# Value projection: the bias added by VectorE in PSUM in place of a TensorE step with a block of ones

### What is the reference?

```python
# B=4 batches, S=512 tokens, HID=512; 16 query heads of 128 in pairs, 8 key/value heads in pairs
qkv = hidden @ Wqkv_w.T + Wqkv_b
q, k, v = split(qkv)                        # v: B x S x 4 groups x 256
p1 = softmax(causal(q[..., 0] @ k[..., 0].T * scale))
p2 = softmax(causal(q[..., 1] @ k[..., 1].T * scale))
o = (p1 - lam * p2) @ v                     # then RMS norm, out_w, out_b
x = layernorm(x + attention)
x = layernorm(x + gated_selective_scan(ctx, x))   # 16 states per channel, 512 channels
x = layernorm(x + routed_experts(x))
```

### What does the change do?

The block of ones and the two rows (high and low part) of the bias are gone, and with them the matmul that put the bias into the bank ahead of a value block, four loads' splitting by ScalarE and VectorE, and the three preparing instructions of VectorE. The bias of a group is now loaded over all 128 partitions, in two buffers. Once TensorE has done a value block, VectorE adds the bias to the bank in place; ScalarE waits for that before it writes the high part. In VectorE's order the addition stands right before `proj_low` for c = 7, and one scan piece before it for c = 6.

```diff
     def load_vb(sp, g):
-        if g > 0:
-            sp.wait_ge(S["vb_lo"], g)
-        for row in VB_ROWS:
-            sp.dma_start(vraw[row:row + 1, :], d["v_bias"][g:g + 1, :]).then_inc(S["vb_loaded"], 16)
+        if g > 1:
+            sp.wait_ge(S["v_biased"], 8 * (g - 1))
+        sp.dma_start(vb[:, g % 2, :], d["v_bias"][g:g + 1, :].broadcast_to([P, VC])) \
+            .then_inc(S[f"vb_loaded{g % 2}"], 16)
...
             else:
-                if c == 6 and j == 0:
-                    pe.wait_ge(S["vb_lo"], g + 1)
-                nc.tensor.matmul(psP[:, :], one[:, :], vb[:, :, :].rearrange("p a b -> p (a b)"),
-                                 start=True, stop=False)
                 for t in range(2):
                     out = psP[:, t * E2:(t + 1) * E2]
                     t0 = (2 * (c - 6) + t) * P
                     for k in range(KT):
                         mm = three(out, x, w, lambda a: a[:, k, t0:t0 + P], lambda a: a[:, k, QC + KC:GC],
-                                   False, t == 1 and k == KT - 1)
+                                   t == 0 and k == 0, t == 1 and k == KT - 1)
...
                 t = 2 * (c - 6)
+                act.wait_ge(S["v_biased"], 2 * it + c - 5)
                 nc.scalar.copy(v[0][:, it % 2, t:t + 2, :].rearrange("p a b -> p (a b)"), psP[:, :]) \
                     .then_inc(S["proj_hi"], 1)
...
+        def add_bias(r):
+
+            it, c = divmod(r, 8)
+            g = it // B
+            psP = proj_bank(r)
+            if c >= 6:
+                if c == 6 and it % B == 0:
+                    dve.wait_ge(S[f"vb_loaded{g % 2}"], 16 * (g // 2 + 1))
+                dve.wait_ge(S["proj_done"], r + 1)
+                nc.vector.tensor_tensor(psP.rearrange("p (a b) -> p a b", a=2), psP.rearrange("p (a b) -> p a b", a=2),
+                                        vb[:, g % 2, :].unsqueeze(1).broadcast_to([P, 2, VC]), ALU.add) \
+                    .then_inc(S["v_biased"], 1)
...
             if 2 * p + AHEAD < NPROJ:
+                add_bias(2 * p + AHEAD)
                 proj_low(2 * p + AHEAD)
...
+            if 2 * p + 1 + AHEAD < NPROJ:
+                add_bias(2 * p + 1 + AHEAD)
             if p < NM:
                 scan(4 * p + 3)
             if 2 * p + 1 + AHEAD < NPROJ:
                 proj_low(2 * p + 1 + AHEAD)
```

More of the change, by code:

```diff
@@ L510 @@
     W_AT.update(split_pairs(_g))
-VB_ROWS = (0, 32)
 VB_AT = {8 * (4 * _g - 1) + 4: _g for _g in range(1, G)}
@@ L542, in attend_and_scan @@
     bias = sb("qk_bias", [P, G, 6])
-    vraw = sb("vb_raw", [P, VC])
-    vb = sb("vb_rows", [P, 2, VC], F32R)
-    one = sb("one_rows", [P, P], F32R)
+    vb = sb("v_bias", [P, 2, VC])
+    place.at += 4 * (VC + P)
     subln = sb("subln", [P, 2])
@@ L582, in attend_and_scan @@
     dA = banks[:, 7, :]
-    names = ("bias_loaded", "bias_scaled", "subln_scaled", "one_done", "stage_loaded0", "stage_loaded1",
-             "stage_hi", "stage_lo", "vb_loaded", "vb_hi", "vb_lo", "xa_loaded", "xb_loaded",
+    names = ("bias_loaded", "bias_scaled", "subln_scaled", "stage_loaded0", "stage_loaded1",
+             "stage_hi", "stage_lo", "vb_loaded0", "vb_loaded1", "v_biased", "xa_loaded", "xb_loaded",
              "proj_done", "proj_hi", "proj_lo", "scores_done", "max_done", "exp_done", "comb_step", "probs_done",
@@ L851, in tensor @@
             return
-        pe.wait_ge(S["one_done"], 3)
         for r in range(2, AHEAD):
@@ L894, in stage_high @@
                                      scale=subln[:, t % 2:t % 2 + 1]).then_inc(S["stage_hi"], 1)
[L896 to L904, removed]
         def proj_high(r):
@@ L991, in start @@
             stage_high(n)
-            if n == 3:
-                vb_high(0)
         if stages is not None:
@@ L1029, in scalar @@
                 stage_high(W_AT[2 * p])
-            if 2 * p in VB_AT:
-                vb_high(VB_AT[2 * p])
             if p % 16 == 2 and p < NM:
@@ L1177, in start @@
             stage_low(n)
-            if n == 3:
-                vb_low(0)
         if stages is not None:
@@ L1191, in vector @@
         dve.wait_ge(F["bc_stored"], 16 * B)
+        add_bias(6)
         proj_low(6)
@@ L1206, in vector @@
                 stage_low(W_AT[2 * p])
-            if 2 * p in VB_AT:
-                vb_low(VB_AT[2 * p])
             if p % 16 == 2 and p < NM:
@@ L1246, in ahead_scaled @@
             .then_inc(S["bias_scaled"], 1)
[L1247 to L1255, removed]
         dve.wait_ge(S["bias_scaled"], 1)
```

### Where does the old version spend its time?

The page is one execution under the profiler, slowest core; times in us unless marked ns, Lnnn a source line. Parts: engine busy times, 40 slices in busy tenths (PEclk is TensorE's granted clock), DMA queues, the critical chain, the costliest instruction groups (busy, mean ns, idle before and its releaser), DMA issues.

```text
span 1590.8 us, 23120 instructions
## 1 busy us (share of the span) xinstructions
PE 1388.5 (87%) x7536; PEld 1129.3 (71%) x7536; DVE 1293.4 (81%) x2377; ACT 1043.0 (66%) x2411; POOL 1132.2 (71%) x613
## 2 busy tenths in 40 slices
PE   5546799999899999899999899986488998998996
PEld 1114688887788887788888788875366676676784
DVE  5998788999889899788999788897548678587575
ACT  4887566766667667566676566664457667577484
POOL 1346489988789888799888699997586257266273
PEclk8767899999999999999999899998699999999997
DMA  6484556676865767665777655665442022112121
GB/s 211 162 290 174 179 137 144 177 186 144 220 162 118 178 183 187 178 164 125 182 181 198 154 163 133 153 175 119 118 146 77 28 96 81 71 50 67 35 67 60
DMA packets 130313, 225.50 MB, mean 142 GB/s; under 512 B 11705, under 2 KB 61377, under 8 KB 128657
## 3 DMA queue, kind: packets, MB, share of 16 engines
q1 hardware_dynamic: 88720, 156.90, 30.9%
q0 software_dynamic: 9792, 35.66, 14.2%
q10 hardware_dynamic: 31680, 31.46, 6.1%
HBM read 145.99 MB, written 77.99 MB: 141 GB/s over the span
## 4 chain that ended last, share of the span: by engine, by line
PE 43%; DVE 21%; issue 13%; POOL 12%; ACT 6%; DMA 4%; SPq 0%; POOLq 0%; ACTq 0%; DVEq 0%
PE banks L600 11%; PE banks L602 10%; PE banks L601 10%; POOL act_buf L1974 7%; DMA x_lo<-scratch_xs 2%; DVE negmax L1112 2%; PE banks L1520 2%; PE banks L1522 2%; PE banks L1521 2%; DVE state L1172 2%; DVE prob L1126 2%; DVE banks L412 1%; DVE banks L441 1%; ACT banks L931 1%; DVE qT_lo L1102 1%
## 5 line engine op out<-in xcount | busy, mean ns | idle before, releaser
L1305 POOL TENSOR_TENSOR state<-state,Cn 128x1024 f32<-128x1024 f32 x100 | 242.1, 2421 | 79.9 <-DVE state L1172 79.1
L1974 POOL TENSOR_TENSOR act_buf<-act_buf,wb 128x512 f32<-128x512 f32 x128 | 165.2, 1292 | 165.7 <-ACT act_buf L1880 163.6
L1280 POOL TENSOR_TENSOR state<-dtu_sb,Bn 128x1024 f32<-128x1024 f32 x103 | 247.1, 2400 | 15.0 <-issue 10.1
L1172 DVE TENSOR_TENSOR_SCAN state<-banks,state 128x512 f32<-128x512 f32 x206 | 250.1, 1214 | 2.6 <-ACT banks L985 2.0
L985 ACT ACTIVATE banks<-dt_sb,negA 128x512 f32<-128x512 f32 x256 | 177.1, 692 | 102.2 <-DVE state L1172 82.8
L600 PE MATMUL banks<-x_hi,w_hi 128*128 128x512 f32 (+1 forms) x512 | 188.6, 368 | 35.1 <-DMA x_lo<-scratch_xs 13.8
L602 PE MATMUL banks<-x_hi,w_lo 128*128 128x512 f32 (+1 forms) x512 | 178.9, 350 | 0.0
L601 PE MATMUL banks<-x_lo,w_hi 128*128 128x512 f32 (+1 forms) x512 | 178.3, 348 | 0.0
L2039 DVE TENSOR_TENSOR hid_lo<-banks,hid_hi 128x512 fp32r<-128x512 f32 x136 | 93.7, 689 | 59.4 <-ACT hid_hi L1892 57.6
L600 PEld LDWEIGHTS banks<-x_hi,w_hi 128*128 128x128 f32 x512 | 101.8, 199 | 55.3 <-issue 16.7
L2049 DVE TENSOR_TENSOR banks<-banks,act_buf 128x512 f32<-128x512 f32 x136 | 94.4, 694 | 52.3 <-POOL act_buf L1974 27.4
(11 more groups left out here) (226 smaller groups left out, 4561.4 us busy)
## 6 DMA issues: line engine op xcount, KB each, us to landing
scratch_y<-state POOLq DMA_DIRECT2D x52, 512.0 KB, 5.8
Cn<-scratch_bc SPq DMA_DIRECT2D x64, 256.0 KB, 4.7
Bn<-scratch_bc SPq DMA_DIRECT2D x64, 256.0 KB, 4.0
scratch_acc<-acc_sb SPq DMA_DIRECT2D x64, 256.0 KB, 2.1
wb<-scratch_wT SPq DMA_DIRECT2D x64, 256.0 KB, 3.2
x_hi<-scratch_xs ACTq DMA_DIRECT2D x30, 512.0 KB, 5.7
x_lo<-scratch_xs ACTq DMA_DIRECT2D x30, 512.0 KB, 9.0
acc_sb<-scratch_acc SPq DMA_DIRECT2D x48, 256.0 KB, 3.2
```

The lines of the kernel that those rows point to most:

```text
L1172: nc.vector.tensor_tensor_scan(row, dA[:, :], row, 0.0, ALU.mult, ALU.add) \
L1280: nc.gpsimd.tensor_tensor(ring(k), dtu[:, 2 * h:2 * h + 2, :], Bn[:, state % NB, :].unsqueeze(1).broadcast_to([P, 2, T]), ALU.mult).then_i ...
L1305: nc.gpsimd.tensor_tensor(to, ring(k), Cn[:, state % NB, :].unsqueeze(1).broadcast_to([P, 2, T]), ALU.mult).then_inc(S["gated"], 1)
L1974: nc.gpsimd.tensor_tensor(act_[:, N % 3, :], act_[:, N % 3, :], wb[:, E % 3, :], ALU.mult) \
```

### How fast was the old version?

| what | value |
|---|---|
| median of three executions | 1598.51 us |
| the profiled execution's own time | 1592.9 us |
| its span | 1590.8 us |
| busy over the span: PE, DVE, ACT, POOL | 1388.5, 1293.4, 1043.0, 1132.2 us |
| busy from 240 to 700 us: PE, DVE, ACT, POOL | 438.25, 411.79, 311.08, 396.19 us |
| matmul with the block of ones (L781) | 32 times, median 479 ns, from 162.6 to 1045.3 us |
| high part of the values (L921, ACT) | 32 times, median 585 ns |
| low part of the values (L1107, DVE) | 32 times, median 680 ns |

### Faster or slower?

Slower: a run takes 0.72% more time than it did.

The changed kernel took 1607.90 us (median of five executions, 1604.71 to 1611.98), the kernel before beside it 1596.72 us (1592.77 to 1601.80). The ratio is 1.0072, with a 95% interval of 1.0055 to 1.0090, that is 9 to 14 us more. The profiled execution has a span of 1609.9 us, against 1590.8 us; the one after lies at the upper end of its five times and the one before at the lower end, so less is read from the two spans than from the steps inside them. The granted clock of TensorE was 0.939 to 0.943 in the five executions and 0.938 to 0.946 in those of the kernel before, so the clock does not explain the difference.

What follows compares the result with a forecast made beforehand. The prediction took TensorE and VectorE to bound the kernel in turns, each in fixed order. Its terms, -3.7 + 6.7 + 2.4 = +5.4 us (0.34%), gave 1604 us, range 1594 to 1617 us.

Steps and rivals of the forecast that it cites:

- the worst case: VectorE pays in full: 32 additions of 0.68 us and 16 waits of about 0.7 us, 33 us, less the saving.
- The saving: Removed matmuls with ones: only the 16 for c = 7 shorten the chain, 0.23 us each, 3.7 us.
- The first block: Addition for c = 6, between pT_lo and negmax: delays negmax, softmax and TensorE 0.42 us, 16 times, +6.7 us.
- The second block: Addition for c = 7 and wait for ScalarE: 1.4 us more, nearly all absorbed, 0.15 us a block, +2.4 us.
- The loads and the start-up outside the chain: The loads and the start-up work lie outside the chain; nothing charged in the sum.

### Why was the prediction right, and which of its terms were not?

**The cause.** The kernel got 0.72% slower (1607.9 against 1596.7 us) mainly because the additions for the first value block of each iteration (c = 6) stand in a row of VectorE's work that has no gap: from the low part of the turned probabilities (pT_lo) to the low part of the values (v_lo) and the row maximum (negmax) behind it. TensorE may start its next block only when v_lo is written. With the addition v_lo starts 0.60 us later behind pT_lo, TensorE starts the block 0.58 us later, and what TensorE waits for v_lo rose from 0.7 to 6.4 us in all. The steps with such a block grew by 0.6 us each, 8.6 us over 14 steps. With the addition in these blocks alone, and the other block left with a matmul of the old size, the kernel took 6.2 us more than before. With the whole change, but that addition cut to 32 columns, it took only 2.2 us more; the changed kernel takes 11.5 us more by its ratio. The second cause is a wait of ScalarE at the three changes of group, told below, which is almost as large in the steps (8.2 us); most of it was undone by a change of order, which gave back 4.5 us. Against the two stand 4.3 us that the steps got shorter elsewhere: 1.8 us in eight steps with the second block and 2.5 us by the splitting that is gone.

**Direction and size.** The forecast was 1604 us, +5.4 us, in a range of 1594 to 1617 us, with 0.46 for within 0.5% and 0.42 for slower. The direction and the range held; the growth was twice the forecast (+11.2 us between medians), past the 0.5% bound, so the likeliest class was not the one that came. That the time stayed inside the range is not a sign that the terms were right, as two costs were too small and one saving was left out. Nor did the range reach the worst case that the prediction itself named, 33 us less the saving, or about +29 us.

**The saving (-3.7 us).** The prediction said that of the 32 removed matmuls only the 16 of the second value block (c = 7) lie on the chain, 0.23 us each. This held in place and price: with neither matmul nor addition the usual steps with that block were 0.2 us shorter, those with the first block no shorter, and the kernel took 4.2 us less than before (2.4 to 6.1 us by the interval), of which some 2.4 us belong to the splitting of the bias, below. How much the matmuls are worth at all 16 places is not shown, as three of them fall in steps whose length scatters by some us.

**The first block (+6.7 us, 0.42 us each).** The prediction said that the addition delays the row maximum by 0.68 us less 0.26 us of idle time in front of it, and that the softmax and with it TensorE wait for that. The place in VectorE's row was right; the path to TensorE and the gap were not. The row maximum did come 0.61 us later, but with the addition in the first blocks alone TensorE waited no longer than before for what the softmax delivers (22.3 us against 22.4 us for pT_lo). What it waited for is v_lo, which frees the bank for the next block: 6.4 us against 0.7 us. And the idle time of 0.26 us came from a single place, the last step of the first group of heads, where TensorE stood idle for 3.43 us. In the usual step the kernel before had pT_lo, scan, v_lo and negmax at 283.20, 283.79, 284.92 and 285.50 us, with no gap; the next block started at 285.67 us, as soon as v_lo was done. There the step grew by 0.56 us. The full price is 0.60 us, not 0.68, because VectorE starts the next instruction 0.60 us after the addition starts. That the forecast of this term came near (6.7 us for 16 places, against 8.6 us measured in 14) is in part luck: the row maximum of the path that was named is delayed by the same 0.6 us as v_lo.

**The second block (+2.4 us, nearly all absorbed).** In usual steps this was right, even too careful: VectorE adds, waits 0.71 us for ScalarE and writes the low part, which ends 1.4 us later in the step, and the step still is 0.2 us shorter than before on average. What the prediction missed are the steps at the three changes of group. It looked only at VectorE. ScalarE works through its instructions in order, and behind the high part of this block it has two loads of x to send and, at a change of group, a piece of the next weights to split. In one such step the addition held it for 1.45 us, a load then took it 1.56 us to send, and VectorE stood idle for another 1.59 us for the split weights. These six steps grew by 8.2 us. When ScalarE sent the loads and split the weights before it waited for the addition, they grew by 2.6 us, and the whole kernel took 7.0 us more than before in place of 11.5 us. The Trainium skill says in PSUM — Partial Sum Buffer, section "Engine vs sequencer instructions", that ScalarE's and VectorE's queues are strict FIFO; the traces agree: the split needs nothing from the addition, and still began only at 590.69 us, behind the high part (588.45 us) and both loads, while it began ahead of the high part once the order was changed.

**The loads and the start-up outside the chain.** Half wrong, in the good direction. The prediction put the work beside the blocks at nothing. But the change also removes the splitting of each next group's bias in the middle of the run, where the kernel before had two instructions of 0.61 us on ScalarE and one of 0.68 us on VectorE. All six kernels without it have those three steps 0.8 us shorter, 2.5 us in all. That it is the splitting is read from the rows; it was not put back by itself.

**The sum, corrected.** +8.6 (first block, 14 steps) + 8.2 (changes of group) - 1.8 (second block, 8 steps) - 2.5 (splitting gone) = +12.5 us. Against the forecast, the first block cost 0.6 us a time in place of 0.42 us, the 2.5 us were not counted, and the changes of group, which the prediction did not set apart, are the largest miss: 8.2 us, where the prediction charged the second block 2.4 us in all 16 places.

**The rest at the changes of group.** With ScalarE's order mended 2.6 us are left, nearly all in the step after the block. In two of the three such steps (+0.7 us each) it is one instruction: VectorE splits a piece of the weights in 1.39 us in place of 0.68 us, and it now starts while GpSimd is at a multiplication over 128x1024 and ends 0.55 us behind GpSimd. The kernel with the addition in the second block alone has this in all three places, the one with the first block alone in none, and grows accordingly. In the third step (+1.5 us) VectorE waited 1.6 us for the high part of a key block. That the changes of group cost 5.5 us with the addition in the second block alone and 8.2 us with it in both lies, for one half, in how long ScalarE's second load took to send in the three steps with the block: 0.76, 1.83 and 0.73 us with the second alone, 0.99, 1.56 and 1.80 us with both, while the steps grew by 0.8, 1.9 and 0.8 us and by 1.0, 1.6 and 2.2 us. All this is read from the traces; no run changed it by itself.

**What stays open.** Why the same load takes longer to send in one step than in another is not known. The other half of that difference goes with VectorE's waits of 1.7 and 1.4 us for key blocks in two of the steps behind; what lengthens them was not looked into.

### What carries over to other kernels?

Work that is moved from one busy engine to another costs what the receiving engine's row of work has no gap for at that place: measure the gap in several repetitions of the pattern, and not in the one that happens to show a wait. Then look up which result of that row the other engine waits for: here it was the one that frees the shared bank, and not the one that feeds the softmax. A new wait on an in-order engine also holds all that stands behind it: list the loads and conversions that come next on that engine, and put those that do not need the result ahead of the wait.

### What did the runs show of the hardware?

- An fp32 addition of a bank of PSUM and an operand of SBUF shows 0.69 us for 512 columns and 0.19 us for 32, while the next instruction of VectorE starts after 0.60 and 0.10 us. The Trainium skill's page VectorE: DVE Perf Modes, section "The TRN2 errata — SBUF-src ops pay a fixed extra latency per instruction", has (N + 151) / 0.96 ns for an fp32 tensor_tensor addition, 691 ns at 512; the trace agrees with 691 ns in the median, and on a chain of work 0.60 us is the number to use.
- Sending the same load of x from ScalarE took 0.65 us in most iterations of the kernel before, but 0.67 to 1.80 us in the changed kernel, where it is sent 2 us later in the step, and 0.65 us again in most when it was moved back. What it collided with was not looked into.
- VectorE's splitting of 128x512 weights from two operands of SBUF took 0.68 us in step 29 of the kernel before and 1.39 us with the loads first, where it started 1.58 us into a GpSimd multiplication of 2.42 us and ended 0.55 us after that. In all seven kernels the slow ones of steps 13, 29 and 45 (1.35 to 1.39 us) start inside such a multiplication, and the fast ones (0.68 us) do not.
